# Softplus in one activation by halves, in a causal attention layer with mixture of experts on eight cores

## The chip, the cores and the metric

One Trainium2 chip, all eight of its cores, each running the same program on its own rows. The metric is the device time of one execution in microseconds, that of the slowest core. A core's engines are called by the names of the profile: PE is TensorE (matrix products; PEld its weight loads), ACT is ScalarE (activations and copies), DVE is VectorE, POOL is GpSimd and SP is SyncE. In this kernel POOL and SP only issue transfers, each from a queue of its own that it works through in order.

## The reference, cut to what matters

The input is 4 sequences of 4096 tokens with 1024 features, and 16 heads of 64. The layer is attention with residual and layer norm, then a mixture of 8 experts (each a 1024 x 1024 matrix, the two best per token) with residual and layer norm.

```python
scores = jnp.einsum('bhqd,bhkd->bhqk', q, k) * hs ** (-0.5)
p = jax.nn.softplus(scores)
p = p * p
causal = jnp.tril(jnp.ones((t, t), dtype=p.dtype))
p = p * causal
attn = p / (jnp.sum(p, axis=-1, keepdims=True) + 1e-09)
out = jnp.einsum('bhqk,bhkd->bhqd', attn, v)
...
return (x - m) / jnp.sqrt(v + eps)
```

The softmax of usual attention is replaced by a squared softplus, softplus(s) = ln(1 + exp(s)), normalised by its row sum. The last line is the layer norm.

## The kernel before, in words

Two cores share a sequence. Each has four slots of 512 query rows, and computes the keys and values of all 16 heads for itself. Work on heads goes in 8 head pairs (`hp`), one head in the upper and one in the lower 64 rows of the PE array.

The front loads x and the weights and computes all queries into `qall` (ACT copies them out of PSUM, 512 columns at a time). Attention follows in two passes over the 8 head pairs, 16 units in all. Pass 0 does slots 0 and 1 (keys up to 1024 and 2048), 4 + 8 = 12 pairs of key tiles per head pair; pass 1 does slots 2 and 3, 12 + 16 = 28 pairs. That makes 96 + 224 = 320 pairs. What follows is the tail, with the second half of the tokens' projection, layer norm and experts.

A *pair* is one turn of the loop over `j`, lines 910 to 1009: two key tiles of 128 keys for two heads and 512 queries. It has these steps.

- Scores: four products into `psS`, 128 x 2048 values in PSUM, of which each half of 1024 columns is one key tile of both heads. The first product waits for the Exp of the pair before (`s_exp_prev`), since the banks are the same.
- Value products of the pair two before (`pop_av`, `emit_av`): four products of `pbb` with `vb` into `psA` and `psB`, with a 65th column that sums the rows. After a slot's last pair, DVE copies out the two results and the two row sums (four copies).
- Up to two K/V groups for the next unit (`kv_groups`, lines 287 to 385): products of a chunk of x (`xkb`, 512 tokens, two buffers) with `wqK` into `psK` or `psV` in turn, and DVE's copy into `kb` or `vb`. A chunk is one K group and four V groups; a unit has four chunks, so 20 groups. They fill pairs 1 to 10 of a unit. I call that the first part of a head pair, and pairs 11 to the end, which have none, its second part. After a chunk's last V group the POOL queue gets the load of the chunk after next; after the last group it gets the load of `wqK` and of the first two chunks for the unit after the next.
- One step of the epilogue of a finished head pair (`queue_epilogue`): an addition, two reciprocals on DVE, four writes of row sums to DRAM (`scr`), and two broadcasts back (`bcb`) with a product on `attn` behind each. These writes and broadcasts are in the POOL queue too, and wait there for their turn.
- In pass 1, once all epilogues of pass 0 are out, up to three steps of the work on the first half of the tokens (`post_thunks`): projection, layer norm (`mk_ln_batch`, lines 591 to 618), transposes, router, `gating` (an Exp of its own), then 128 expert groups (`mk_exp`: eight products into `psK` or `psV` and one DVE instruction that adds them to `stream`). Expert weights are loaded over `qall` through the POOL queue (`mk_ewload`). Of the steps with products at most one is done per pair.
- The activation, lines 974 to 985: ACT computes Exp of the 2048 scores into `t_exp`, then Ln of 1 + `t_exp` into `spb`. There is one `spb`, so Ln waits for the square of the pair before (`spb_user[0]`).
- DVE squares `spb` into one of two halves of `pbb`; in the last four pairs of a slot it also multiplies with the causal mask.

The order of each engine's instructions is the order in which this loop emits them; waits are on semaphores. Every instruction is recorded by the helper that plays the list back, so all of them carry line 1066 in the profile, and groups are told apart by their tiles.

Of the kernel before, what the change touches and what calls it, by code (L numbers as in the profile page):

```python
# [15 lines left out]
NHP = 8  # L16
# [48 lines left out]
def build_program(debug=DEBUG):  # L65
# [35 lines left out]
    ewh2 = A("ewh2", [128, 8192], BF16, offset=OFF_WPT).ap()  # L101
    xq0 = A("xq0", [128, 8192], BF16, offset=OFF_T).ap()
    xq1 = A("xq1", [128, 8192], BF16, offset=OFF_ATTN).ap()
    t_exp = A("t_exp", [128, 2048], BF16, offset=OFF_T).ap()
    spb = A("spb", [128, 2048], BF16, offset=OFF_SP).ap()
    pbb = A("pbb", [128, 4096], BF16, offset=OFF_P).ap()
    bcb = A("bcb", [128, 512], BF16, offset=OFF_BC).ap()
    rsb2 = [A("rsb0", [128, 1024], F32, offset=OFF_RS).ap(),
# [32 lines left out]
    with contextlib.ExitStack() as ctx:  # L141
# [245 lines left out]
                    yield gV  # L387

        s_exp_prev = 0
        s_ln_prev = 0  # L390
        v_sq_prev = 0
        t_av_prev = ctr["T"]
        av_evac_prev = 0
# [132 lines left out]
        def post_thunks(half):  # L526
# [64 lines left out]
            def mk_ln_batch(which, c0, cnt=8):  # L591
                def f():
                    key = "stats" if which.startswith("ln1") else "stats2"
                    wts = [(sem["V"], st[(key, t)])
                           for t in range(c0, c0 + cnt)]
                    v2 = emit("v", "tensor_scalar", lnm16[:, c0:c0 + cnt],
                              lnm16[:, c0:c0 + cnt], 1.0 / D, None, ALU.mult,
                              w=wts, i=[("V", 1)])
                    v3 = emit("v", "tensor_scalar", lnq16[:, c0:c0 + cnt],
                              lnq16[:, c0:c0 + cnt], 1.0 / D, None, ALU.mult,  # L600
                              w=[(sem["V"], v2)], i=[("V", 1)])
                    v4 = emit("v", "tensor_tensor", lnv16[:, c0:c0 + cnt],
                              lnm16[:, c0:c0 + cnt], lnm16[:, c0:c0 + cnt],
                              ALU.mult, w=[(sem["V"], v3)], i=[("V", 1)])
                    v5 = emit("v", "tensor_tensor", lnv16[:, c0:c0 + cnt],
                              lnq16[:, c0:c0 + cnt], lnv16[:, c0:c0 + cnt],
                              ALU.subtract, w=[(sem["V"], v4)], i=[("V", 1)])
                    v5e = emit("v", "tensor_scalar", lnv16[:, c0:c0 + cnt],
                               lnv16[:, c0:c0 + cnt], 1e-5, None, ALU.add,
                               w=[(sem["V"], v5)], i=[("V", 1)])  # L610
                    sx = emit("s", "activation", lnr16[:, c0:c0 + cnt],
                              lnv16[:, c0:c0 + cnt], AF.Ln,
                              w=[(sem["V"], v5e)], i=[("S", 1)])
                    sy = emit("s", "activation", lnr16[:, c0:c0 + cnt],
                              lnr16[:, c0:c0 + cnt], AF.Exp, scale=-0.5,
                              w=[(sem["S"], sx)], i=[("S", 1)])
                    st[("rstd", which)] = sy
                return f

# [268 lines left out]
        for si, (hp, p) in enumerate(seq):  # L888
# [19 lines left out]
            for slot in PASS_SLOTS[p]:  # L908
                npair = PAIRS[slot]
                for j in range(npair):  # L910
                    wts = []
                    if s_exp_prev:
                        wts.append((sem["S"], s_exp_prev))
                    else:
                        wts.append((sem["S"], qall_s[NHP - 1]))
                    tcn = (2 * j + 1) // 4
                    if p == 0 or tcn >= 4:
                        wts.append((sem["V"], kv_kevac[(hp, p)][tcn]))
                    if slot == PASS_SLOTS[p][0] and j == 0 and kr:
                        wts.append((sem[kr[0]], kr[1]))  # L920
                    t_sc = 0
                    for kk in range(2):
                        kgi = 2 * j + kk
                        for h in range(2):
                            r0, r1 = (0, 64) if h == 0 else (64, 128)
# [3 lines left out]
                                kb[r0:r1, kbase + 128 * kgi:kbase + 128 * kgi + 128],  # L929
                                qall[r0:r1, 2048 * hp + 512 * slot:2048 * hp + 512 * slot + 512],  # L930
                                start=True, stop=True,
                                w=(wts if (kk == 0 and h == 0) else ()),
                                i=([("T", 1)] if (kk == 1 and h == 1) else ()))
                    if len(av_queue) >= 2:
                        pop_av()
                    if not (slot == PASS_SLOTS[p][0] and j == 0):
# [34 lines left out]
                            v_cool[0] = 1  # L971
                    par = gpair[0] % 2
                    gpair[0] += 1
                    wexp = [(sem["T"], t_sc)]
                    if s_ln_prev:
                        wexp.append((sem["S"], s_ln_prev))
                    s_exp_prev = emit("s", "activation", t_exp,
                                      psS[:, 0:2048], AF.Exp,
                                      w=wexp, i=[("S", 1)], scale=0.125)
                    wln = [(sem["S"], s_exp_prev)]  # L980
                    if spb_user[0]:
                        wln.append((sem["V"], spb_user[0]))
                    s_ln_prev = emit("s", "activation", spb, t_exp, AF.Ln,
                                     w=wln, i=[("S", 1)], bias=1.0)
                    v_sq_raw = emit("v", "tensor_tensor",
                                    pbb[:, 2048 * par:2048 * par + 2048],
                                    spb, spb, ALU.mult,
                                    w=[(sem["S"], s_ln_prev),
                                       (sem["T"], t_av_prev)], i=[("V", 1)])
                    spb_user[0] = v_sq_raw  # L990
                    v_sq_prev = v_sq_raw
                    if j >= npair - 4:
                        vw = [(sem["V"], v_sq_raw)]
# [154 lines left out]
```

How the kernel before makes its waits and increments, by code:

```python
            def run(eng):  # L1058
                for waits, method, args, kw, incs in recs[key]:
                    for s, val in waits:
                        if val:
                            eng.wait_ge(s, val)
                    if method == "wait_ge":
                        eng.wait_ge(*args)
                        continue
                    instr = getattr(eng, method)(*args, **kw)
                    for nm, n in incs:
                        instr.then_inc(sem[nm], n)
```

## Time and profile before

| what | us |
|---|---|
| runs shown: lowest, median, highest of 3 | 2046.49, 2113.99, 2114.13 |
| span of the execution profiled, slowest core (core 3) | 2040.2 |
| spans of the eight cores in that execution | 2009.8 to 2040.2 |
| first Exp of attention starts | 140.54 |
| pass 0: Exp of its first pair to Exp of pass 1's first pair | 450.54 |
| pass 1: from there to the end of the last Ln | 1054.72 |
| PE, DVE, ACT busy over the span | 1456.4, 1155.7, 1234.5 |

The span is from the first to the last instruction of the core; the time of a run has some us of start and end around it, and the run that the execution profiled stands beside is the lowest. Times of rows are microseconds from the start of the span, unless marked ns. "<-" after a tile names what it was computed from, "x320" how many instructions a group has, and "idle before" how long the engine stood before these instructions and which engine's instruction ended that.

### The profile page before, as it was taken

What the parts mean: (1) busy time and instruction counts of PE and PEld (TensorE: products, weight loads), DVE (VectorE), ACT (ScalarE), POOL (GpSimd) and SP (SyncE); (2) the same over time, 40 slices, a digit from 0 to 9 for tenths busy, and PEclk for the clock granted to TensorE, in tenths of its full rate; (3) what the DMA queues carried; (4) which work ended last, traced back from release to release, by engine and by line L of the source; (5) the groups of instructions that cost most, each with busy time, mean ns of one, the idle gap of its engine ahead of it and who ended that gap; (6) DMA issues with size and microseconds to landing.
All of it is one profiled execution on the core that took longest, in us unless ns stands there. A gap on an engine that the chain in (4) does not pass through costs nothing.

```text
span 2040.2 us, 26095 instructions; the slowest of 8 cores (2009.8 to 2040.2 us)
## 1 busy us (share of the span) xinstructions
PE 1456.4 (71%) x7968; PEld 638.4 (31%) x7968; DVE 1155.7 (57%) x1524; ACT 1234.5 (61%) x687; POOL 245.5 (12%) x362
## 2 busy tenths in 40 slices
PE   1967666666777785758887887688884436599991
PEld 0433333333333232323433333234331112344440
DVE  0026757777666666655666555456667437444446
ACT  0229867888887979969788696597897720000000
POOL 1000111111111010020110200201100001022110
PEclk9978887888898989889999999899996758599995
DMA  9888677876875033281471833714300023144542
GB/s 159 111 120 129 106 154 127 127 114 105 139 119 79 1 66 55 42 119 22 81 101 28 114 57 59 107 22 81 50 1 6 0 72 119 22 77 70 82 63 82
DMA packets 146384, 162.47 MB, mean 80 GB/s; under 512 B 8784, under 2 KB 135888, under 8 KB 146128
## 3 DMA queue, kind: packets, MB, share of 16 engines
q0 software_dynamic: 137328, 128.10, 44.1%
q1 hardware_dynamic: 8928, 32.71, 4.4%
q8 instruction: 75, 1.23, 0.2%
q14 instruction: 53, 0.43, 0.1%
HBM read 269.65 MB, written 16.97 MB: 140 GB/s over the span
## 4 chain that ended last, share of the span: by engine, by line
PE 32%; ACT 28%; DMA 17%; DVE 11%; issue 10%; POOL 1%; DVEq 1%; ACTq 0%; SPq 0%; POOLq 0%
ACT spb L1066 14%; ACT t_exp L1066 14%; PE psK L1066 13%; PE psV L1066 11%; DMA xkb<-xkf 6%; PE psS L1066 4%; DVE pbb L1066 3%; DMA qall<-ew 3%; PE psA L1066 2%; DMA bcb<-scr 2%; DMA xq<-xqf 2%; PE psB L1066 2%; DMA scr<-rsb 2%; DVE rsb L1066 2%; DVE stream L1066 2%
## 5 line engine op out<-in xcount | busy, mean ns | idle before, releaser
L1066 ACT ACTIVATE t_exp<-psS 128x2048 bf16<-128x2048 f32 x320 | 600.7, 1877 | 225.2 <-PE psS L1066 202.5
L1066 ACT ACTIVATE spb<-t_exp 128x2048 bf16<-128x2048 bf16 x320 | 611.2, 1910 | 83.9 <-DVE pbb L1066 41.7
L1066 DVE TENSOR_TENSOR pbb<-spb 128x2048 bf16<-128x2048 bf16 x320 | 390.1, 1219 | 270.8 <-ACT spb L1066 254.1
L1066 PE MATMUL psS<-qall,kb 64*128 64x512 bf16 x1280 | 211.4, 408 | 217.8 <-ACT t_exp L1066 195.9
L1066 PE MATMUL psA<-pbb,vb 128*65 128x512 bf16 x640 | 272.2, 425 | 78.4 <-DVE vb L1066 31.3
L1066 PE MATMUL psB<-pbb,vb 128*65 128x512 bf16 x640 | 268.8, 420 | 0.0
L1066 ACT ACTIVATE lnr<-lnv 128x4 f32<-128x4 f32 (+1 forms) x6 | 1.2, 206 | 365.0 <-DVE lnv L1066 365.0
L1066 DVE SCALAR_TENSOR_TENSOR stream<-psK,gates,stream 128x512 f32<-128x512 f32 x128 | 95.8, 748 | 144.2 <-PE psK L1066 143.8
L1066 PE MATMUL psK<-qall,h1fm 128*128 128x512 bf16 x512 | 128.0, 395 | 53.4 <-DMA qall<-ew 39.8
L1066 DVE TENSOR_TENSOR pbb<-pbb,mkb 128x2048 bf16<-128x2048 bf16 x128 | 156.8, 1225 | 13.4 <-DVE pbb L1066 0.2
L1066 PEld LDWEIGHTS psA<-pbb,vb 128*65 128x65 bf16 x640 | 74.5, 116 | 275.1 <-issue 246.4
L1066 DVE SCALAR_TENSOR_TENSOR stream<-psV,gates,stream 128x512 f32<-128x512 f32 x128 | 95.7, 748 | 103.6 <-PE psV L1066 103.2
L1066 PEld LDWEIGHTS psS<-qall,kb 64*128 64x128 bf16 x1280 | 43.2, 95 | 339.5 <-issue 337.2
L1066 POOL DMA_DIRECT2D xkb<-xkf x64 | 57.3, 897 | 745.2 <-PE psK L1066 438.2
L1066 PE MATMUL psV<-qall,h1fm 128*128 128x512 bf16 x512 | 124.0, 386 | 12.5 <-DVE kb L1066 6.7
L1066 PE MATMUL psK<-ewh,h1fm 128*128 128x512 bf16 x512 | 122.6, 383 | 6.4 <-DVE g_t L1066 6.4
L1066 PE MATMUL psV<-ewh,h1fm 128*128 128x512 bf16 x512 | 121.2, 380 | 0.0
L1066 DVE CAST kb<-psK 128x512 bf16<-128x512 f32 x32 | 22.1, 692 | 160.6 <-PE psK L1066 160.3
L1066 PE MATMUL psK<-xkb,wqK 128*128 128x512 bf16 x256 | 77.9, 459 | 31.4 <-DMA xkb<-xkf 22.6
L1066 PE MATMUL psS<-xq,wqA 128*128 128x512 bf16 x256 | 62.2, 407 | 45.5 <-DMA xq<-xqf 41.5
L1066 PEld LDWEIGHTS psB<-pbb,vb 128*65 128x65 bf16 x640 | 76.3, 119 | 40.5 <-issue 12.3
L1066 PEld LDWEIGHTS psK<-qall,h1fm 128*128 128x128 bf16 x512 | 50.2, 100 | 116.9 <-issue 64.8
(90 smaller groups left out, 1421.7 us busy)
## 6 DMA issues: line engine op xcount, KB each, us to landing
xkb<-xkf POOLq DMA_DIRECT2D x64, 1024.0 KB, 11.9
qall<-ew POOLq DMA_DIRECT2D x64, 256.0 KB, 7.3
ewh<-ew POOLq DMA_DIRECT2D x64, 256.0 KB, 6.0
wqK<-wq POOLq DMA_DIRECT2D x16, 512.0 KB, 8.3
stream<-xot SPq DMA_DIRECT2D x16, 512.0 KB, 11.4
wqA<-wq POOLq DMA_DIRECT2D x8, 768.0 KB, 20.9
out<-stream SPq DMA_DIRECT2D x12, 512.0 KB, 2.6
kvs<-vb SPq DMA_DIRECT2D x8, 520.0 KB, 11.0
```

The lines of the kernel that those rows point to most:

```text
L1066: instr = getattr(eng, method)(*args, **kw)
```

## The change

Exp and Ln become one Softplus. It is issued twice per pair, on 1024 columns each, and each of the two score groups of the next pair waits for the Softplus that read its own half of `psS`; the score groups signal separately as well. The result goes into `spb2[par]`, two buffers in turn, in the places of `t_exp` and `spb`, so that a Softplus waits for the square of two pairs before. In `mk_ln_batch` Ln and Exp with scale -0.5 become a reciprocal on DVE and a Sqrt on ACT. The square, the mask, the value products and the order of everything else are as they were.

```diff
-    t_exp = A("t_exp", [128, 2048], BF16, offset=OFF_T).ap()
-    spb = A("spb", [128, 2048], BF16, offset=OFF_SP).ap()
+    spb2 = [A("spb0", [128, 2048], BF16, offset=OFF_T).ap(),
+            A("spb1", [128, 2048], BF16, offset=OFF_SP).ap()]
...
-                    sx = emit("s", "activation", lnr16[:, c0:c0 + cnt],
-                              lnv16[:, c0:c0 + cnt], AF.Ln,
-                              w=[(sem["V"], v5e)], i=[("S", 1)])
+                    v5r = emit("v", "reciprocal", lnv16[:, c0:c0 + cnt],
+                               lnv16[:, c0:c0 + cnt],
+                               w=[(sem["V"], v5e)], i=[("V", 1)])
                     sy = emit("s", "activation", lnr16[:, c0:c0 + cnt],
-                              lnr16[:, c0:c0 + cnt], AF.Exp, scale=-0.5,
-                              w=[(sem["S"], sx)], i=[("S", 1)])
+                              lnv16[:, c0:c0 + cnt], AF.Sqrt,
+                              w=[(sem["V"], v5r)], i=[("S", 1)])
...
+                    t_scs = []
                     for kk in range(2):
+                        wts = []
+                        if s_half_prev[kk]:
+                            wts.append((sem["S"], s_half_prev[kk]))
...
-                                w=(wts if (kk == 0 and h == 0) else ()),
-                                i=([("T", 1)] if (kk == 1 and h == 1) else ()))
+                                w=(wts if h == 0 else ()),
+                                i=([("T", 1)] if h == 1 else ()))
+                        t_scs.append(t_sc)
...
-                    wexp = [(sem["T"], t_sc)]
-                    if s_ln_prev:
-                        wexp.append((sem["S"], s_ln_prev))
-                    s_exp_prev = emit("s", "activation", t_exp,
-                                      psS[:, 0:2048], AF.Exp,
-                                      w=wexp, i=[("S", 1)], scale=0.125)
-                    wln = [(sem["S"], s_exp_prev)]
-                    if spb_user[0]:
-                        wln.append((sem["V"], spb_user[0]))
-                    s_ln_prev = emit("s", "activation", spb, t_exp, AF.Ln,
-                                     w=wln, i=[("S", 1)], bias=1.0)
+                    spb = spb2[par]
+                    for kk in range(2):
+                        wexp = [(sem["T"], t_scs[kk])]
+                        if spb_user[par] and kk == 0:
+                            wexp.append((sem["V"], spb_user[par]))
+                        s_half_prev[kk] = emit(
+                            "s", "activation",
+                            spb[:, 1024 * kk:1024 * kk + 1024],
+                            psS[:, 1024 * kk:1024 * kk + 1024], AF.Softplus,
+                            w=wexp, i=[("S", 1)], scale=0.125)
+                    s_exp_prev = s_half_prev[1]
                     v_sq_raw = emit("v", "tensor_tensor",
                                     pbb[:, 2048 * par:2048 * par + 2048],
                                     spb, spb, ALU.mult,
-                                    w=[(sem["S"], s_ln_prev),
+                                    w=[(sem["S"], s_exp_prev),
                                        (sem["T"], t_av_prev)], i=[("V", 1)])
-                    spb_user[0] = v_sq_raw
+                    spb_user[par] = v_sq_raw
```

## Rows read from the trace of the kernel before

**Rows 1.** Busy us: length, PE, PEld, DVE, ACT, POOL, PEclk, DMA; pass 0, 1.
```profile
140.54:591.08 450.54, 309.77 (x2044) 147.44 (x2044) 309.93 (x413) 363.55 (x192) 68.23 (x101) 0.86 0.77 124
591.08:1645.80 1054.72, 779.34 (x4204) 323.13 (x4204) 639.43 (x797) 849.43 (x455) 107.17 (x160) 0.91 0.36 56
```

**Rows 2.** Groups by shape: busy us, mean ns | idle before, releasers.
```profile
L1066 ACT ACTIVATE spb<-t_exp 128x2048 bf16<-128x2048 bf16 x320 | 611.2, 1910 | 83.9 <-DVE pbb L1066 41.7 <-ACT t_exp L1066 1.7 <-DVE stream L1066 0.4
L1066 ACT ACTIVATE t_exp<-psS 128x2048 bf16<-128x2048 f32 x320 | 600.7, 1877 | 225.2 <-PE psS L1066 202.5 <-PE psB L1066 0.4
L1066 DVE TENSOR_TENSOR pbb<-spb 128x2048 bf16<-128x2048 bf16 x320 | 390.1, 1219 | 270.8 <-ACT spb L1066 254.1 <-PE psB L1066 11.8 <-ACT probs L1066 1.9
...
L1066 DVE TENSOR_TENSOR pbb<-pbb,mkb 128x2048 bf16<-128x2048 bf16 x128 | 156.8, 1225 | 13.4 <-DVE pbb L1066 0.2
...
L1066 DVE SCALAR_TENSOR_TENSOR stream<-psK,gates,stream 128x512 f32<-128x512 f32 x128 | 95.8, 748 | 144.2 <-PE psK L1066 143.8
...
L1066 ACT CAST qall<-psS 128x512 bf16<-128x512 f32 x32 | 18.8, 586 | 42.7 <-PE psS L1066 42.7
...
L1066 ACT ACT_TABLE_LOAD x1 | 1.3, 1283 | 45.6 <-PE psS L1066 45.6
```

**Rows 3.** Timeline, a steady pair of pass 1: start, us, engine [idle before].
```profile
1064.98 1.91 ACT L1066 ACTIVATE spb<-t_exp 128x2048 bf16<-128x2048 bf16 x1
...
1065.08 0.61 PE L1066 MATMUL psS<-qall,kb 64*128 64x512 bf16 x4 [0.81 <-ACT t_exp L1066]
...
1066.51 1.89 PE L1066 MATMUL psK<-qall,h1fm 128*128 128x512 bf16 x8
1066.98 1.88 ACT L1066 ACTIVATE t_exp<-psS 128x2048 bf16<-128x2048 f32 x1
...
1069.11 0.61 PE L1066 MATMUL psS<-qall,kb 64*128 64x512 bf16 x4 [0.71 <-ACT t_exp L1066]
```

**Rows 4.** Waits (us, times): pass 0; pass 1; 1511.6 to 1593.1; 973.17 to 1030.74.
```profile
PE psS L1066 <- ACT t_exp L1066: 55.6, 54, 2.2
...
PE psS L1066 <- ACT t_exp L1066: 140.3, 122, 8.1
...
PE psS L1066 <- ACT t_exp L1066: 19.4, 10, 8.1
...
PE psS L1066 <- ACT t_exp L1066: 0.4, 1, 0.4
```

**Rows 5.** Chain of waits, a head pair of pass 0: start, us, what.
```profile
433.65 2.92 PE psK L1066 x8
...
463.42 4.11 DMA bcb<-scr
...
470.85 17.17 DMA xkb<-xkf
...
488.26 2.90 PE psK L1066 x8
```

**Rows 6.** Timeline of the GpSimd engine in the same head pair.
```profile
453.74 1.50 POOL L1066 DMA_DIRECT2D scr<-rsb  x3
```

**Rows 7.** Busy time in that head pair, between its first K evacuation and 453.74.
```profile
436.73:453.74 17.01, 12.72 (x107) 6.72 (x104) 16.02 (x21) 14.08 (x8) 2.31 (x3) 0.97 0.52 65
```

**Rows 8.** Busy time of the ACT-paced stretches of pass 1, three of eight.
```profile
645.47:715.04 69.57, 51.50 (x228) 18.11 (x227) 50.14 (x55) 64.39 (x35) 0.00 (x0) 0.95 0.09 14
...
1030.74:1099.19 68.45, 55.59 (x270) 21.50 (x269) 41.40 (x43) 64.38 (x34) 3.16 (x5) 1.00 0.37 56
...
1593.10:1645.80 52.70, 28.09 (x100) 7.63 (x100) 18.38 (x16) 49.22 (x27) 0.00 (x0) 0.72 0.00 1
```

**Rows 9.** Chain of waits before the first expert product of pass 1.
```profile
891.84 20.12 DMA qall<-ew
```

**Rows 10.** Busy time in the tail's expert products, cores 3 and 6.
```profile
1785.00:1989.00 204.00, 204.00 (x947) 92.51 (x946) 88.84 (x119) 0.00 (x0) 39.60 (x56) 1.00 0.47 73
...
1785.00:1989.00 204.00, 178.51 (x815) 81.08 (x829) 98.86 (x135) 0.41 (x2) 35.44 (x50) 0.95 0.43 73
```

More of the change, by code:

```diff
@@ L389, in build_program @@
         s_exp_prev = 0
-        s_ln_prev = 0
+        s_half_prev = [0, 0]
         v_sq_prev = 0
@@ L910, in build_program @@
                 for j in range(npair):
[L911 to L921, printed above, removed]
-                    for kk in range(2):
+                    t_scs = []
+                    for kk in range(2):
+                        wts = []
+                        if s_half_prev[kk]:
+                            wts.append((sem["S"], s_half_prev[kk]))
+                        else:
+                            wts.append((sem["S"], qall_s[NHP - 1]))
+                        tcn = (2 * j + 1) // 4
+                        if p == 0 or tcn >= 4:
+                            wts.append((sem["V"], kv_kevac[(hp, p)][tcn]))
+                        if slot == PASS_SLOTS[p][0] and j == 0 and kr:
+                            wts.append((sem[kr[0]], kr[1]))
+                        t_sc = 0
                         kgi = 2 * j + kk
```

## The prediction

> **What bounds the kernel now.** I read the page's busy shares first, then the two attention stages stretch by stretch, the groups of instructions by shape, the waits in each stage, single pairs in the timeline, and last the chain of work inside one head pair of pass 0. No engine is full over the whole span, so the question is which one paces each stage. Attention is pass 0 (96 pairs, 450.54 us) and pass 1 (224 pairs, 1054.72 us); the rest, some 535 us of front and tail, holds no score activation [rows 1].
>
> ACT works two activations per pair, 1.877 us for Exp and 1.910 us for Ln [rows 2]. A steady pair of pass 1 shows the rhythm: TensorE's score groups start at 1065.08 and 1069.11, 4.03 us apart, which is the two activations and 0.09 and 0.15 us between them (Ln from 1064.98, the next Exp at 1066.98). In between TensorE begins its expert group at 1066.51, ends it at 1068.40, and stands 0.71 us until Exp has left the score banks [rows 3]. That pair is paced by ACT. In pass 1 TensorE waits 140.3 us for Exp, in pass 0 55.6 us [rows 4].
>
> Pass 0 is another matter. Its eight head pairs take 56.3 us each on the mean, where 12 pairs of 4.03 us would be 48.4. From one first K group to the next (433.65 to 488.26, 54.6 us) I can walk without meeting ACT: the K and V evacuations, squares, masks and two reciprocals keep VectorE at 16.02 of 17.01 us until the reciprocals are out; then a scratch write is issued at 453.74, the broadcast is issued at 463.42 and takes 4.11 us, the second one follows, and the next x chunk, behind them on the GpSimd queue, takes 17.17 us to land at 488.02 [rows 5 to 7]. 20 us of VectorE and 34.5 us of transfers make the 54.6.
>
> **The change part by part.**
>
> *The activation.* 640 passes over 2048 columns become 640 over 1024. No row has 1024 columns. The 512-column copy from the same banks takes 0.586 us and Exp on 2048 1.877 us [rows 2]; a line through both gives 0.586 + 512 x 1.291/1536 = 1.016 us. With about 0.12 us between instructions a pair is 2 x 1.14 = 2.27 us of ACT instead of 4.03. The bounds from the nearest rows are 2 x 0.586 and 2 x 1.910 plus gaps, 1.4 to 4.06; I take 2.27, since both ends are rows of the same engine and Exp, Ln and the copy lie close to one line.
>
> *What is late next in pass 1.* With ACT at 2.27 the steady pair is TensorE's: scores, four value products and one expert group run from 1065.08 to 1068.40, some 3.2 us [rows 3]. So 0.8 of 4.03 us is to be had in such a pair, not 1.76. Eight stretches hold those pairs, the second part of each head pair, where no K/V groups are left. Their length less TensorE's busy time: 69.57-51.50 = 18.1, 68.79-41.77 = 27.0, 56.64-45.71 = 10.9, 68.45-55.59 = 12.9, 70.07-57.39 = 12.7, 56.36-46.06 = 10.3, 69.71-57.43 = 12.3, and for the last one, where ACT at 13 x 2.27 = 29.5 is longer than TensorE's 28.09, 52.70-29.5 = 23.2 [rows 8] (its first, fourth and last). The sum is 127 us, and is the upper end. The lower end is what TensorE waits for Exp in them: the 140.3 us of the pass less 19.4 between 1511.6 and 1593.1 [rows 4] and less some 16 in the other first parts, 105. I take the middle, 116.
>
> The first parts of the head pairs carry two K/V groups and an expert group each pair; there pairs last 4.4 to 7.5 us already, TensorE and VectorE pace them, and TensorE's wait for Exp is 0.4 us in the fourth one's first part [rows 4]. The 19.4 us sit where VectorE is busy with layer norm. Where gains before the first expert product arise they end at its weights, which take 20.12 us to land at 911.96 whatever ACT does [rows 9]. Bounds 0 and 35; I take 5.
>
> *Pass 0.* The loop above has no ACT in it, so I give it 1 us a head pair, 8 in all. Bounds 0 and 55.6 [rows 4].
>
> *The split waits, the second buffer.* Each score half now waits for its own half, one wait and one semaphore more per pair. On TensorE's queue the value products, K/V groups and expert group stand behind the second wait, and VectorE's evacuations behind those. At 3.2 us a pair both halves are read about 2.5 us after the scores began, before TensorE returns, so the cost is nothing; in pairs without an expert group it is what ACT's 2.27 already counts. The Ln buffer waited for the square before it, 41.7 us over the run [rows 2]; with two buffers that goes, but those pairs are VectorE's, and the value products still wait for the square. Nothing taken. If the cover goes, VectorE paces (a rival below).
>
> *The layer norm and table loads.* One of two activations on at most 8 columns becomes a reciprocal on them, which I take as even. But Softplus, Sqrt and Exp of the gating must be resident in turn. The trace has one load, of 1.283 us, for a program that alternates Exp and Ln 320 times [rows 2], so those two share a table. If no two of the three do: four visits inside attention (layer norm one, gating, layer norm two in two parts) with a load there and a load back, three more in the tail: 11 x 1.283 = 14.1 us, some hidden under VectorE. ACT runs in order, so the next Softplus stands behind each. Bounds 0 and 14.1; I take 13, since the visits come where other engines wait for ACT.
>
> The Trainium skill, "ScalarE: Activation LUTs", section "What ACT_TABLE_LOAD costs", speaks against this edit: a switch costs about 2.66 us, as a drain of 1.38 us goes with the 1.283. The trace agrees on the load to the nanosecond and shows no drain. By the page 11 switches are 29 us, and the total below would be about 1946 by it.
>
> **The sum.** The execution profiled spans 2040.2 us; I set it against the run of 2046.49, 6.3 us of start and end around it. The median of the three runs, 2113.99, is 67.5 above, and the sum isn't made against that. 2046.5 - 116 - 5 - 8 + 13 = 1930.5, so 1930 us, 5.7% less. What can be told from no change is 2%, 41 us.
>
> **The rivals.**
>
> *Pass 0 speeds up too.* If the chunk load is issued earlier because TensorE finishes chunks sooner, the 55.6 us go as well: 1930 - 48 = 1883 us. For it: TensorE does wait for Exp there. Against: VectorE's full 17 us and the fixed transfers [rows 5 to 7].
>
> *VectorE takes ACT's place in pass 1.* In a masked pair it has square 1.219, mask 1.225 and the expert evacuation 0.748 [rows 2], 3.2 us, and the value products wait for the mask. If masked pairs gain nothing (five of 17 in a stretch, 0.8 each), seven stretches lose 28 us: 1958 us. For it: 3.2 is no less than TensorE's own 3.2, so any slip shows. Against: it is busy 41.40 of 68.45 us [rows 8].
>
> *TensorE's clock falls.* The place is pass 1 and the expert products of the tail, the price is its busy time over the clock. 779.34 us at a granted 0.91 [rows 1] is 709 at full speed, with 204 of the tail 913. The gain of 116 is gone when 913/c = 983 + 116, at c = 0.83; below it the change loses, and under 0.80 by over 2%. At 0.81 the time is 2046.5 - 116 + 144 = 2075 us. Against: between 1785 and 1989 core 3 is busy throughout at 1.00, the 2.4 GHz level, and the least favoured core, 6, at 0.95 [rows 10], and the clock is lowest, 0.72, where it is busy 28.09 of 52.70 us [rows 8]. For: the gap of 67.5 us between runs, unexplained by this trace. The Trainium skill, "TensorE: Matmul & The Clock Gate", Part 1, says that a die is held to 13/16 of full clock when three of its cores run dense products; by that rule this rival would hold, and the two cores' clocks in that stretch disagree with it for this execution.
>
> *Softplus isn't one pass.* If a half takes as long as a whole activation, 1.9 us, a pair is again 4.06 us and only the loads are left: about 2060 us. Against: three different operations lie on one line per column.
>
> **How the numbers follow.** Forecast 0.62, pass 0 too 0.13, VectorE 0.10, clock 0.08, Softplus 0.04, the rest 0.03. The first three are faster by over 2% (below 2005): 0.85. Softplus and half of the clock's chance and a little more are within 2%: 0.09; the rest slower, 0.06. The range goes below the pass-0 case and up to the 2% line, which takes in the VectorE case and the page's loads: 1865 to 2005.
>
> **What would show it.** Softplus at about 1.02 us, twice 320. Steady pairs of pass 1 3.1 to 3.4 us apart, TensorE without waits for ACT there. Pass 0 still near 440 us, with the first K group waiting longer for its chunk. Some 12 table loads. The prediction is wrong if pass 0 shortens by over 20 us, if masked pairs stay at 4 us, if halves take over 1.3 us, or if the granted clock of pass 1 falls below 0.85.

## Result, and the profile after

The changed kernel takes a median of 1941.28 us over four runs, 1920.08 at the lowest. On the same chip the kernel before had a median of 2080.24 and a lowest run of 2046.04. The ratio is 0.9459, with a 95% interval of 0.938 to 0.9538: faster, by 5.4%. One run of the changed kernel (2008.79) and the runs of before near 2114 are ones in which one die's clock was lower, and the ratio leaves them out. The forecast was 1930, and its range, 1865 to 2005, holds both the lowest run and the median.

The run profiled is the one of 1920.08; its slowest core, 0, spans 1918.3 us, the eight cores 1890.6 to 1918.3, with granted clocks of 0.893 to 0.903. I cut both executions at the squares of the first pair of each pass and of the last pair (core 3 before, core 0 after):

| stage | before | after | difference |
|---|---|---|---|
| to the first square | 144.6 | 142.4 | -2.2 |
| pass 0 | 450.6 | 450.9 | +0.3 |
| pass 1 | 1050.6 | 929.3 | -121.3 |
| tail | 394.4 | 395.7 | +1.3 |
| span | 2040.2 | 1918.3 | -121.9 |

So on these two cores all of it came from pass 1. Medians over the eight cores say nearly the same: pass 0 448.4 and 438.4, pass 1 1040.8 and 927.9, tail 393.6 and 395.0. Pass 0 differs much from core to core, from 433 to 452 us in the changed kernel and from 440 to 457 before, so its 10 us are within that spread.

The same two windows as in [rows 1], in the changed kernel (length, then busy PE, PEld, DVE, ACT, POOL, granted clock, DMA share, GB/s):

```profile
140.31:592.67 452.36, 311.13 (x2050) 150.31 (x2048) 308.22 (x415) 187.71 (x195) 68.24 (x101) 0.86 0.78 125
592.67:1521.47 928.80, 757.65 (x4198) 319.03 (x4196) 628.81 (x797) 441.56 (x458) 107.19 (x160) 0.93 0.41 63
```

ACT's work is halved in both passes. In pass 0 this buys next to nothing. In pass 1 PE's busy time falls only from 779 to 758 us, while the stage falls by more than 120: what went was idle time of PE.

The groups that answer to [rows 2], by shape (busy us, mean ns | idle before, releasers):

```profile
L1068 ACT ACTIVATE spb<-psS 128x1024 bf16<-128x1024 f32 x640 | 618.1, 1021 | 748.9 <-PE psS L1068 598.0 <-DVE pbb L1068 53.2 <-DVE vb L1068 51.2
...
L1068 PE MATMUL psK<-xkb,wqK 128*128 128x512 bf16 x256 | 73.9, 441 | 45.0 <-DMA xkb<-xkf 41.1 <-DVE rsb L1068 3.5 <-DMA wqK<-wq 0.5
...
L1068 ACT ACT_TABLE_LOAD x12 | 15.4, 1283 | 441.9 <-DVE lnv L1068 360.4 <-PE psS L1068 46.1 <-DVE logit L1068 35.4
```

A half takes 1.021 us, and it now waits for the scores: the releaser of most of ACT's idle time is PE. There are 12 table loads of 1.283 us where there was one.

A steady pair of pass 1, to be read beside [rows 3] (timeline: start, us, engine, [idle before]):

```profile
1003.44 0.60 PE L1068 MATMUL psS<-qall,kb 64*128 64x512 bf16 x4
...
1003.99 1.94 ACT L1068 ACTIVATE spb<-psS 128x1024 bf16<-128x1024 f32 x2 [1.31 <-PE psS L1068]
...
1004.35 1.22 DVE L1068 TENSOR_TENSOR pbb<-spb 128x2048 bf16<-128x2048 bf16 x1
...
1004.87 1.89 PE L1068 MATMUL psK<-qall,h1fm 128*128 128x512 bf16 x8
...
1006.69 0.61 PE L1068 MATMUL psS<-qall,kb 64*128 64x512 bf16 x4
```

The score groups start 3.25 us apart instead of 4.03, no PE line carries an idle time, and ACT stands 1.31 us before each pair. The square that starts at 1004.35, in the middle of this pair's Softplus, belongs to the pair before: the second buffer lets ACT run one pair ahead of DVE. The busy times of the 12 us around it show the same (columns as above):

```profile
1000.00:1012.00 12.00, 12.00 (x61) 4.65 (x60) 7.47 (x8) 7.33 (x8) 1.45 (x3) 1.00 0.06 8
```

PE is busy throughout, at full clock, the 2.4 GHz level; so are the other seven cores in that window (11.89 to 12.00 us, clock 1.00).

PE's waits, first of pass 0, then of pass 1 (engine, group, what it waited for: us in total, times, longest):

```profile
PE psA L1068 <- DVE vb L1068: 51.5, 33, 4.0
PE psK L1068 <- DMA xkb<-xkf: 32.3, 6, 8.7
PE psV L1068 <- DMA xkb<-xkf: 29.6, 7, 10.4
...
PE psS L1068 <- ACT spb L1068: 2.9, 5, 1.2
...
PE psS L1068 <- ACT spb L1068: 41.8, 40, 9.9
PE psA L1068 <- DVE pbb L1068: 29.4, 23, 3.7
```

In [rows 4] the waits for Exp were 55.6 and 140.3. The other waits of PE in pass 0 before were these:

```profile
PE psA L1066 <- DVE vb L1066: 29.8, 28, 2.8
PE psK L1066 <- DMA xkb<-xkf: 13.2, 5, 3.7
PE psV L1066 <- DMA xkb<-xkf: 13.0, 2, 12.3
```

In pass 0 the wait for ACT is 2.9 us now, and the pass is as long as before: PE waits for the chunks of x instead, 61.9 us where it was 26.2, and for DVE's copies into `vb`, 51.5 where it was 29.8. The chain of waits through one head pair shows why (start, us, what; it answers to [rows 5]):

```profile
431.09 3.53 PE psK L1068 x8
...
453.50 0.50 POOL scr L1068
453.99 10.70 DMA scr<-rsb
...
465.99 3.77 DMA bcb<-scr
470.80 0.51 POOL bcb L1068
...
473.09 14.35 DMA xkb<-xkf
487.69 3.57 PE psK L1068 x8
```

It is the loop of before, 56.6 us from K group to K group against 54.6, with no activation in it.

### The profile page after: what moved, and what is told of

It reads as the page before. It is cut to its first block, busy times and chain, and to the rows that moved or that the text cites. A ratio compares the mean times of both kernels' runs of the same rounds, so it can differ in the third digit from the quotient of the medians.

```text
span 1918.3 us, 26306 instructions; the slowest of 8 cores (1890.6 to 1918.3 us)
## 1 busy us (share of the span) xinstructions
PE 1434.1 (75%) x7968; PEld 636.6 (33%) x7968; DVE 1145.0 (60%) x1530; ACT 654.0 (34%) x692; POOL 245.5 (13%) x362
## 4 chain that ended last, share of the span: by engine, by line
PE 48%; DMA 22%; DVE 16%; issue 11%; ACT 2%; POOL 1%; DVEq 1%; SPq 0%; POOLq 0%; ACTq 0%
PE psK L1068 17%; PE psV L1068 16%; DMA xkb<-xkf 9%; DVE pbb L1068 7%; PE psS L1068 6%; PE psA L1068 5%; PE psB L1068 4%; DMA scr<-rsb 3%; DMA qall<-ew 3%; DVE rsb L1068 2%; DMA xq<-xqf 2%; DMA bcb<-scr 2%; DVE stream L1068 2%; DMA wqA<-wq 1%; DVE lnm L1068 1%
## 5 line engine op out<-in xcount | busy, mean ns | idle before, releaser
L1068 ACT ACTIVATE spb<-psS 128x1024 bf16<-128x1024 f32 x640 | 618.1, 1021 | 748.9 <-PE psS L1068 598.0
L1068 PE MATMUL psA<-pbb,vb 128*65 128x512 bf16 x640 | 262.1, 410 | 117.5 <-DVE vb L1068 52.0
L1068 PE MATMUL psB<-pbb,vb 128*65 128x512 bf16 x640 | 256.5, 401 | 0.0
L1068 PE MATMUL psS<-qall,kb 64*128 64x512 bf16 x1280 | 219.2, 408 | 47.0 <-ACT spb L1068 44.7
L1068 PE MATMUL psK<-xkb,wqK 128*128 128x512 bf16 x256 | 73.9, 441 | 45.0 <-DMA xkb<-xkf 41.1
L1068 PE MATMUL psV<-xkb,wqK 128*128 128x512 bf16 x256 | 70.0, 423 | 40.3 <-DMA xkb<-xkf 38.6
L1068 PE MATMUL psV<-wqK,xkb 128*128 128x128 bf16 x1024 | 84.9, 230 | 2.3 <-DVE kb L1068 1.0
```

What stands on the lines that cost most here:

```text
L1068: instr = getattr(eng, method)(*args, **kw)
```

## The experiments

Ratios are to the kernel before on the same chip. Lengths of stages are medians over the eight cores, cut at the squares; the changed kernel has 438.4, 927.9, 395.0 for pass 0, pass 1 and tail, and in a second profile 445.5, 926.4, 396.0. "Second parts" of the head pairs of pass 1 are steady stretches without K/V groups; they went from 68.5 to 70 us to 56.3 in the changed kernel.

**One whole Softplus, one whole wait, two buffers.**

```diff
-                    for kk in range(2):
-                        wexp = [(sem["T"], t_scs[kk])]
...
+                    wexp = [(sem["T"], t_scs[1])]
...
+                    s_whole = emit("s", "activation", spb,
+                                   psS[:, 0:2048], AF.Softplus,
+                                   w=wexp, i=[("S", 1)], scale=0.125)
```

> The changed kernel with one Softplus on 2048 columns per pair, and both score groups of the next pair waiting for it; the two buffers stay. My theory: the gain is ScalarE's shorter pair, and TensorE (3.2 us of work in a steady pair of pass 1) now sets the pace, so halves and their separate waits matter only where a pair has little else on TensorE. A whole Softplus should take 1.88 us; steady pairs stay at 3.2 us; in the pairs without expert group that now take about 2.0 us (the last stretch of pass 1, and some of the second head pair) a pair becomes 0.53 + 1.88 + two handovers of 0.2, some 2.9 us, which over 25 to 30 pairs is 15 to 30 us: a span of 1930 to 1950 us where the changed kernel has 1918. Rival: the split waits carry the gain, since TensorE then stands for the whole Softplus in every pair: at least half of the 122 us is lost, 1980 us or more.

Measured: 1941.12 us, ratio 0.9471 [0.9424, 0.9519], the time of the changed kernel. Pass 1 is 940.5, some 13 us longer; a steady second part is 56.3 as with halves, and the difference sits where pairs have no expert group (second head pair 50.3 against 44.0, last one 61.1 against 52.6). The Softplus of 2048 takes exactly what Exp took, 1877 ns:

```profile
L1066 ACT ACTIVATE spb<-psS 128x2048 bf16<-128x2048 f32 x320 | 600.7, 1877 | 793.9 <-PE psS L1066 655.6 <-DVE pbb L1066 61.6 <-DVE vb L1066 45.2
```

The halves and the split waits bring 13 us in pass 1, which the whole time doesn't show.

**Exp and Ln kept, each in halves with the split waits.**

```diff
-                            psS[:, 1024 * kk:1024 * kk + 1024], AF.Softplus,
+                            t_exp[:, 1024 * kk:1024 * kk + 1024],
+                            psS[:, 1024 * kk:1024 * kk + 1024], AF.Exp,
...
+                            t_exp[:, 1024 * kk:1024 * kk + 1024], AF.Ln,
```

> The other half of the change alone: Exp and Ln stay, but each in halves of 1024 columns (Exp, Exp, Ln, Ln), with each score group waiting for the Exp of its own half; one buffer each and the layer norm as in the kernel before. My theory: ScalarE's work per pair is what paced pass 1, and it stays: four halves at about 0.95 us from start to start, 3.8 to 4.1 us a pair; total within 1.5% of the kernel before, 2020 to 2075 us. Rival: the earlier release of half the score banks is what helped, so that at least 50 us of the gain appear here, 1995 us or less.

Measured: 2017.34 us, 0.9831 [0.9749, 0.9913], between the two expectations; pass 1 1006.6, a steady second part 64.0. ACT is full and a pair is 3.70 us of it, not 4.03 (timeline of ACT):

```profile
1062.78 2.00 ACT L1077 ACTIVATE t_exp<-psS 128x1024 bf16<-128x1024 f32 x2
1064.59 2.08 ACT L1077 ACTIVATE spb<-t_exp 128x1024 bf16<-128x1024 bf16 x2
1066.48 2.02 ACT L1077 ACTIVATE t_exp<-psS 128x1024 bf16<-128x1024 f32 x2
```

Of four halves none depends on the one just ahead of it, and the gaps of 0.09 and 0.15 us between Exp and Ln in [rows 3] are gone. Halves help where ACT paces; in the changed kernel it no longer does.

**Half of ACT's work.** Each Softplus does 512 of its 1024 columns after the first two pairs.

```diff
-                            psS[:, 1024 * kk:1024 * kk + 1024], AF.Softplus,
+                            psS[:, 1024 * kk:1024 * kk + ncol], AF.Softplus,
```

> The changed kernel with each Softplus on the first 512 columns of its half only, after the first two pairs; the other half of the scores isn't passed through Softplus (the square then reads what an earlier pair left there). ScalarE's pair falls from about 1.95 to about 1.2 us. My theory: it no longer paces anything but the lightest pairs, so steady pairs of pass 1 stay at 3.2 us, pass 0 stays within 5 us, and the span falls by no more than 20 us, 1898 to 1918 us. Rival: ScalarE still paces, or its latency stands in every pair's chain: 0.5 us or more off most of the 320 pairs, 1800 to 1860 us.

Measured: 1913.96 us, 0.9332 [0.9275, 0.939]; pass 1 911.9, some 15 us less; pass 0 442.8, between the changed kernel's two profiles. The steady second parts stay at 56.3. ACT's idle time grows to 977.0 us at 594 ns a half:

```profile
L1069 ACT ACTIVATE spb<-psS 128x512 bf16<-128x512 f32 x636 | 345.1, 594 | 977.0 <-PE psS L1069 781.0 <-DVE pbb L1069 86.3 <-DVE kb L1069 59.5
```

So neither pass 0 nor the steady pairs are ACT's any more; some 15 us are what halving the activation still brings, 10 of them in the first, second and last second parts.

**One Softplus buffer instead of two.**

```diff
-                    spb = spb2[par]
+                    spb = spb2[0]
...
-                        if spb_user[par] and kk == 0:
-                            wexp.append((sem["V"], spb_user[par]))
+                        if spb_user[0] and kk == 0:
+                            wexp.append((sem["V"], spb_user[0]))
```

> The changed kernel with one Softplus buffer for all pairs, so that a Softplus waits for the square of the pair before, as Ln did. My theory: the second buffer gives next to nothing, since steady pairs of pass 1 are TensorE's 3.2 us and there VectorE squares long before the next Softplus: second parts of the middle head pairs stay at 56.3 us, the light stretches gain up to 0.5 us a pair, the span is within 15 us of the changed kernel's 1918. Rival: without it ScalarE and VectorE take turns (2 us and 1.2 to 2.5 us), 3.3 to 4.6 us a pair, and a third or more of the gain, 40 us, is lost.

Measured: 2039.96 us, 0.9971 [0.9946, 0.9995]. Nearly the whole gain is gone: pass 1 is 1026.0, a steady second part 64 to 66 us, and pass 0 457.6, 12 to 19 us longer. The theory, 56.3 us as with two buffers, is wrong. ACT now stands 805.9 us for the square, where in [rows 2] it stood 41.7:

```profile
L1068 ACT ACTIVATE spb<-psS 128x1024 bf16<-128x1024 f32 x640 | 620.2, 1021 | 881.9 <-DVE pbb L1068 805.9 <-PE psS L1068 31.2 <-PE psB L1068 29.7
```

The timeline of a pair with an expert group shows one cause:

```profile
1075.10 1.89 PE L1068 MATMUL psV<-qall,h1fm 128*128 128x512 bf16 x8
1075.23 1.94 ACT L1068 ACTIVATE spb<-psS 128x1024 bf16<-128x1024 f32 x2 [1.49 <-DVE pbb L1068]
...
1077.16 0.75 DVE L1068 SCALAR_TENSOR_TENSOR stream<-psV,gates,stream 128x512 f32<-128x512 f32 x1 [2.02 <-PE psV L1068]
...
1077.83 1.22 DVE L1068 TENSOR_TENSOR pbb<-spb 128x2048 bf16<-128x2048 bf16 x1
...
1079.14 1.94 ACT L1068 ACTIVATE spb<-psS 128x1024 bf16<-128x1024 f32 x2 [1.97 <-DVE pbb L1068]
...
1080.35 0.39 PE L1068 MATMUL psS<-qall,kb 64*128 64x512 bf16 x2
...
1081.22 0.39 PE L1068 MATMUL psS<-qall,kb 64*128 64x512 bf16 x2 [0.48 <-ACT spb L1068]
```

The Softplus that the square reads was done at 1077.17, but on DVE's queue it stands behind the expert evacuation, which waits 2.02 us for the expert group; Softplus waits for the square, and the second score group for Softplus. In such a pair expert group, evacuation, square, Softplus and the second score group form one chain, and from Softplus to Softplus (1075.23 to 1079.14) it takes 3.91 us. In the steady second parts pairs of 3.4 to 3.6 us alternate with these.

The larger cause is simpler, and it is the rival of this expectation. Pairs without an expert group lose more: the second part of the second head pair takes 60.2 us instead of 44.0, and no expert evacuation stands ahead of the square there:

```profile
828.10 1.94 ACT L1068 ACTIVATE spb<-psS 128x1024 bf16<-128x1024 f32 x2 [1.49 <-DVE pbb L1068]
830.21 1.23 DVE L1068 TENSOR_TENSOR pbb<-spb 128x2048 bf16<-128x2048 bf16 x1 [1.48 <-ACT spb L1068]
831.52 1.94 ACT L1068 ACTIVATE spb<-psS 128x1024 bf16<-128x1024 f32 x2 [1.49 <-DVE pbb L1068]
```

Softplus and square take turns on the one buffer, 1.94 and 1.23 us with the two handovers between them, 3.43 us a pair. With one buffer a pair isn't shorter than some 3.4 us even where PE has less to do.

**One buffer, with Softplus, square and mask ahead of the evacuations** in the emission order, to see whether that chain is a matter of order alone.

```diff
+                    spb = spb2[0]
+                    for kk in range(2):
...
+                    v_sq_raw = emit("v", "tensor_tensor",
...
                     if not (slot == PASS_SLOTS[p][0] and j == 0):
```

> The kernel with one Softplus buffer (2040 us, second parts of the middle head pairs 64 us), with the Softplus, square and mask of a pair emitted right after the value products, ahead of the K/V evacuations and the expert evacuation of the same pair. My theory: the second buffer is worth so much because VectorE's order puts the square behind the expert evacuation, which waits for TensorE's expert group, so with one buffer the next Softplus waits for expert group, evacuation and square in a row; with the square ahead of the evacuation one buffer is enough: second parts 55 to 60 us, pass 1 at 960 us or less. Rival: the buffer itself is what is missing (ScalarE and VectorE take turns on it): second parts stay at 63 us or more.

Measured: 2040.94 us, 0.9959 [0.9936, 0.9982]. The steady second parts shorten to some 60 us, and their pairs, expert group or not, now nearly all run at the 3.43 us of the two turns:

```profile
1058.84 1.94 ACT L1068 ACTIVATE spb<-psS 128x1024 bf16<-128x1024 f32 x2 [1.49 <-DVE pbb L1068]
1062.26 1.94 ACT L1068 ACTIVATE spb<-psS 128x1024 bf16<-128x1024 f32 x2 [1.49 <-DVE pbb L1068]
```

The first parts of the fourth to seventh head pairs grow from 58 to 66 us to 72 to 79, since the K/V evacuations now stand behind the square: PE's waits in pass 1 for DVE's copies into `kb` and `vb` are 103 us, 30 in the run above. Pass 1 is 1048.0, so neither expectation holds. Over all eight second parts one buffer adds 87 us to the changed kernel's 463, and with the square ahead still 50. By that the order is the smaller part and the turns the larger, and one buffer isn't mended by order.

**One table.** The layer norm's Sqrt and the gating's Exp become Softplus, so that root and exponential are left out, and with them the loads.

```diff
-                              lnv16[:, c0:c0 + cnt], AF.Sqrt,
+                              lnv16[:, c0:c0 + cnt], AF.Softplus,
...
-                          ap(logit, c0, [[128, 128], [1, 64]]), AF.Exp,
+                          ap(logit, c0, [[128, 128], [1, 64]]), AF.Softplus,
```

> The changed kernel with Softplus in place of the layer norm's Sqrt and of the gating's Exp, so that one table serves the whole program; the layer norm's root and the gating's exponential are left out by that, the work is otherwise the same. My theory: 11 of 12 table loads go, each 1.283 us and each behind the wait it serves, so 8 inside attention and 3 in the tail come off the path: 10 to 14 us off the span, 1 to 4 us of it in the tail. Rival one: they are hidden and nothing changes (within 5 us). Rival two: each switch costs some 2.7 us with a drain, so 25 us or more come off.

Measured: 1908.23 us, 0.9329 [0.9286, 0.9371]. Pass 1 916.9 and tail 391.2, together 15 us less than the changed kernel, about what 11 loads of 1.283 take (14.1). The medians of the whole time differ by more, 33 us, but the changed kernel ran on other chips, and the loads lie in these two stages. The timeline of the changed kernel says how a visit looks:

```profile
1458.77 0.18 DVE L1068 RECIPROCAL lnv<-lnv 128x4 f32<-128x4 f32 x1
1459.03 1.28 ACT L1068 ACT_TABLE_LOAD   x1 [12.30 <-DVE lnv L1068]
1460.32 0.20 ACT L1068 ACTIVATE lnr<-lnv 128x4 f32<-128x4 f32 x1
1460.55 1.28 ACT L1068 ACT_TABLE_LOAD   x1
1461.84 3.97 ACT L1068 ACTIVATE spb<-psS 128x1024 bf16<-128x1024 f32 x4
```

The first load starts only when the reciprocal is out, after 12.30 us in which ACT did nothing: it sits behind the wait of the activation that needs it. Each following activation starts 0.01 us after its load.

**Pass 0: the row-sum writes on SP's queue,** in the changed kernel and in the one before; one word each.

```diff
-                        "g", "dma_start",
+                        "y", "dma_start",
                         ap(d_scr, (p_ * 8 + k) * QS, [[512, 1], [1, 512]]),
```

> The changed kernel with the writes of the row sums to DRAM issued from the SP queue in place of the GpSimd queue; nothing else moved. My theory: a head pair of pass 0 is a loop of VectorE work (about 20 us) and then of transfers on the GpSimd queue (row sums out, broadcast back, twice, then the next chunk of x, about 35 us), in which no ScalarE work lies. Off that queue the row sums no longer stand behind a chunk load that waits for its buffer, and land sooner: each head pair of pass 0 becomes 3 to 6 us shorter, pass 0 some 25 to 45 us, and the span 1875 to 1895 us; the steady pairs of pass 1 stay at 3.2 us. Rival: pass 0 is held by VectorE's or TensorE's own work (42 and 34 us of 56 a head pair) and the transfers only fill the gaps: pass 0 within 10 us of the 451 us it has.

> The kernel before with the writes of the row sums issued from the SP queue, as in the run that did it to the changed kernel (pass 0 there: 451 us down to 411 to 426). My theory: in pass 0 the loop through VectorE and the transfers is the longer one (54 to 56 us a head pair) and ScalarE the next (12 pairs of 4.03 us, 48.4 us, and stalls at slot ends on top), so the same edit gains here too, but less: pass 0 falls from 451 to between 425 and 445 us, pass 1 stays within 10 us of 1050. Rival: the transfers bind only once ScalarE is out of the way: pass 0 unchanged within 5 us.

Measured: 1906.89 us, 0.9307 [0.9276, 0.9339], on the changed kernel, and 2023.55, 0.9895 [0.9854, 0.9936], on the one before. Pass 0 is 431.4 and 438.4, so 7 to 14 us shorter on the one and 10 on the other; on the changed kernel four cores lie at 411 to 426 us and four at 437 to 451, within what it has without the edit. That was less than expected: the broadcasts now stand behind a chunk load on POOL's queue (timeline of POOL on the changed kernel with the edit):

```profile
453.43 0.89 POOL L1068 DMA_DIRECT2D xkb<-xkf  x1 [8.91 <-PE psS L1068]
454.30 1.08 POOL L1068 DMA_DIRECT2D bcb<-scr  x2
```

This chunk took 10.80 us to land, and the second of these broadcasts 11.23, landing 1.84 us after it. In pass 0 of this run, over all cores, the 112 broadcasts issued while an earlier load of POOL's queue was under way took 9.0 us on the median, the other 112 3.0.

**The next unit's chunks loaded ahead of the broadcasts,** on top of that.

```diff
+                            elif si + 1 < len(seq):
+                                nh, np_ = seq[si + 1]
...
+                                    load_xk(np_, nh, nt)
```

> The changed kernel with the row sums on the SP queue, and the load of the next unit's first two chunks of x issued as soon as the two last chunks of the unit in hand are done, ahead of the two broadcasts in the GpSimd queue in place of behind them. My theory: the loop of pass 0 ends in that load (17 us), which now starts some 6 us earlier: pass 0 falls by another 15 to 40 us from 411 to 426, as long as the broadcasts don't suffer. Rival: the broadcasts now stand behind a chunk of 1 MB on the same queue, and VectorE, in order, stands for them: pass 0 the same or longer than 426 us.

Measured: 2065.27 us, 1.0095 [1.0058, 1.0132]; pass 0 524.0, 85 us longer, pass 1 984.3, so the rival holds. Two waits, over the whole span, have grown; in the changed kernel they are 47.2 and 0.5 us:

```profile
DVE attn L1073 <- DMA bcb<-scr: 125.3, 26, 8.8
PE psK L1073 <- DMA wqK<-wq: 110.2, 9, 26.2
```

The small broadcasts wait behind the chunks, and so does the load of `wqK`, which the next K group needs first.

**The chain shortened as a whole:** writes in one step on SP's queue, both broadcasts right behind them into two buffers, ahead of the chunk load, with weights and chunks of the next unit early. First in both passes, then with the early loads in pass 0 alone.

```diff
+            def t_scr_bc():
+                for k in range(4):
+                    lg_scr[p_] = emit(
+                        "y", "dma_start",
...
+                            (bcb if s2 == 0 else bcb2)[64 * h:64 * h + 64, :],
...
-                            elif 1 <= si and si + 1 < len(seq):
+                            elif (1 <= si and si + 1 < len(seq)
+                                  and p == 0):
```

> The changed kernel with the chain of transfers of pass 0 made shorter in three places: the row sums go out on the SP queue, all four in one step; both broadcasts of a head pair are issued right behind them (with a second broadcast buffer in pass 0) and ahead of the chunk load that so far went first, while the products that use them stay where they were in VectorE's order; and the next unit's weights and chunks are loaded as soon as their buffers are free. My theory: pass 0 is paced by that chain, 56 us a head pair; with the broadcasts out of it the next chunk starts some 8 to 10 us earlier, and VectorE's 42 us and the chunk loads themselves (four at 10 to 12 us) come next: 46 to 50 us a head pair, pass 0 380 to 410 us in place of a median of 438 over the cores, total 1880 us or less. Rival: the transfer engines or VectorE hold pass 0 whatever the order: pass 0 above 425 us.

> The changed kernel once more, unaltered, on the same chip as the two others, so that they can be set against it: by every theory the ratio to the kernel before that it had, 0.938 to 0.954, and 56.3 us in the second parts of the middle head pairs.

> The run with the shorter chain (pass 0 415 us, pass 1 962 us), but with the early loads of weights and chunks in pass 0 alone, so that pass 1 issues its chunk loads where the changed kernel does. My theory: the 31 us by which pass 0 fell below the changed kernel's 446 on that chip are the chain's, and the 35 us that pass 1 lost are early chunk loads ahead of its broadcasts and expert weights; so both are kept apart here: pass 0 405 to 425 us, pass 1 915 to 935 us, total 1895 to 1915 us, a ratio of 0.925 to 0.937 to the kernel before. Rival: pass 1 loses for another reason (the broadcasts' new place, the row sums on the SP queue, less slack after a quicker pass 0), and stays above 945 us.

Measured: the first 1931.93 us, 0.9424 [0.9397, 0.9451], with pass 0 at 414.9 on the median (409 to 422 on all cores) and pass 1 at 961.6, 35 longer than the changed kernel's beside it. The changed kernel a second time: 1941.21, 0.946 [0.941, 0.951]. The last: **1881.04 us, 0.9224 [0.9204, 0.9244]**, pass 0 406.3, pass 1 923.4, spans 1850.6 to 1879.7. It beats both kernels. Against the changed one, on other chips, its ratio is 0.024 lower, some 48 us, and its pass 0 is 32 to 39 us shorter. Its POOL queue in pass 0 (timeline):

```profile
415.98 0.87 POOL L1123 DMA_DIRECT2D xkb<-xkf  x1 [16.13 <-PE psK L1123]
426.43 2.10 POOL L1123 DMA_DIRECT2D bcb<-scr  x4 [9.58 <-DMA scr<-rsb]
428.49 0.96 POOL L1123 DMA_DIRECT2D xkb<-xkf  x1
429.41 0.94 POOL L1123 DMA_DIRECT2D wqK<-wq  x1
```

All four broadcasts are issued together, and the chunk and the weights follow within 3 us, where in the changed kernel's chain above 7.1 us lie between a broadcast (465.99) and the chunk load (473.09), and the writes go through the same queue. What the early loads cost in pass 1 shows in DVE's wait for broadcasts there: 48.1 us in the first of these runs, 12.0 in the changed kernel and 4.5 in the last. That this is the whole of it was not shown.

## Why the prediction was right, step by step

**Pass 1, the eight stretches: -116 forecast, within 105 to 127.** The forecast's third and sixth stretches begin at pair 14 and its last at pair 15, and the others at pair 11. Cut at the squares of the same pairs, they went from 69.6, 68.8, 56.4, 68.5, 70.1, 56.4, 69.7, 48.6 us to 60.6, 44.0, 45.4, 56.3, 56.3, 45.4, 56.3, 26.5: 117 us less. Cut at the starts of the activations, as the forecast was, it is 128, since ACT now runs ahead of the squares. None of the table loads falls into them. The step that sized it, each stretch down to PE's busy time, was right within 3 us in seven of the eight by the squares: the fourth had 55.59 us of PE in [rows 8] and is 56.3 now. The first stayed 9 us above its 51.50; what holds it was not taken apart. It shows too that masked pairs gained like the others, which was the VectorE rival's question.

**The rest of pass 1: -5 forecast, within 0 and -35.** By the squares it became 4 us shorter (542.6 to 538.7), by the starts of the activations 5 longer, with the eight table loads of pass 1 in it either way. Without these 10.3 us, which the forecast counts apart, it is 14 or 5 us shorter, so the term was sound.

**Pass 0: -8 forecast.** +0.3 on the profiled cores, -10 on the median of eight and -3 in the second profile. The reading behind it, a loop of DVE and transfers without ACT, was right: half of ACT's columns leave pass 0 at 442.8, and the transfers' order, with a second broadcast buffer, takes it to 406.3. The 55.6 us of waiting for Exp were no gain to be had, because PE waits for the chunks and for DVE instead. The rival "pass 0 too" fell.

**Table loads: +13.** 12 loads as forecast; the run without them gained 15. The Trainium skill, "ScalarE: Activation LUTs", section "What ACT_TABLE_LOAD costs", would have had 29 us with its drain of 1.38 a switch; the trace disagrees, as the next activation starts 0.01 us after the load, the load back starts 0.03 us after the activation ahead of it, and the profiled loads add up to what the two stages gained without them.

**Softplus is one pass.** 1.016 us was estimated for a half, 1.021 came. The pair of 2.27 was too long: two halves take 1.94 from the first's start to the second's end, as they overlap instead of leaving 0.12 between them. It mattered only in the last second part, where the forecast left 29.5 us of ACT.

**The clock.** It didn't fall: 0.885 was the mean of the core shown before, 0.894 of the one after, and 1.00 on all eight cores in the dense window of pass 1. The rival of 0.81 fell for the executions compared.

**The second buffer: "Nothing taken".** Here the reasoning was wrong, though the sum wasn't, as it had no term for it. The 41.7 us in [rows 2] were what the single buffer cost while ACT needed 4.03 us a pair; with ACT at 1.94 the same wait is 805.9 us, and the gain shrinks from 5.4% to 0.3%. The step that failed is "those pairs are VectorE's": what counts once ACT is short is the turn of Softplus and square on the one buffer, 3.43 us a pair, where PE needs 3.25 with an expert group and 44.0 us for 17 pairs, 2.6 each, in the second head pair. DVE's order, with the square behind the expert evacuation, adds to it. Sizing the stretches down to PE's busy time took the second buffer for granted, so its worth was in the sum without being seen. A wait priced in the trace of before is priced with the cover that the change takes away. The kernel's gain belongs to Softplus and the second buffer together; the second buffer with Exp and Ln alone was not tried. An estimate from [rows 2] is that it could take off little more than the 41.7 us that ACT stood for the square.

**What lay outside the span.** Forecast against measured in the span: -116.5 and -121.9. The other 4.5 us of the 126.4 between the two runs lie outside it: 6.3 us around the span before, 1.8 after. That the total came so near is partly luck: pass 1 with its eight loads gave some 10 us more than the -111 of the forecast's terms, and on these cores pass 0 gave 8 less.

## What to carry to other kernels

When an engine that paces a stage gets faster, what is gained is the distance to the next engine's own busy time in that stage, stretch by stretch, and not the time taken off the engine: ACT's part of a steady pair fell from 4.03 us to 1.94, and the pair to 3.25. Check each buffer that this engine writes for who frees it, how long writer and reader take in turn, and what stands ahead of the reader in its queue, since a wait that cost 42 us under a slow engine can cost the whole gain under a fast one. A wait that vanishes from a stage whose loop doesn't contain it comes back under another name, here as the transfers on one queue, and shortening that loop brought 32 to 39 us of pass 0 more.

## What the runs showed of the hardware

Independent activations back to back overlap: two halves of 1.021 us take 1.94. Where each needs the one ahead of it they don't: in the steady pair before, Ln started 0.15 us after the end of its Exp, and the next Exp 0.09 us after the end of that Ln [rows 3]. A table load took its 1.283 us and no more, but it was not brought forward into ACT's 12.30 idle us ahead of it. A small transfer issued on POOL's queue while a load issued ahead of it is under way lands at about that load's landing: all 224 writes of row sums in pass 0 of the changed kernel were so placed and took 7.5 us on the median, most of them landing within 1.2 us of the load; one took 10.70, while the broadcast that reads it back, with no load ahead, took 3.77. The broadcasts that the moved writes left behind a load took 9.0 where others took 3.0. Whether the order in the queue holds them or the load on the transfer engines was not separated.
